# Causal mask of the score maxima added by VectorE instead of TensorE, and an earlier start of the first mixture tile

**Trace summary.** The page is one execution under the profiler, slowest core; times in us unless marked ns, Lnnn a source line. Parts: engine busy times, 40 slices in busy tenths (PEclk is TensorE's granted clock), DMA queues, the critical chain, the costliest instruction groups (busy, mean ns, idle before and its releaser), DMA issues. The chain is left out here.

```text
span 2432.3 us, 37243 instructions
## 1 busy us (share of the span) xinstructions
PE 2312.3 (95%) x13558; PEld 1015.2 (42%) x13660; DVE 1918.6 (79%) x4133; ACT 1433.0 (59%) x2820; POOL 276.1 (11%) x398
## 2 busy tenths in 40 slices
PE   5999999999999999999999999979899998999898
PEld 3543333333333433333333333332355554666354
DVE  4898989888988889998889888851377765788675
ACT  2326777777777776777777776756411111676553
POOL 4320000000000001000000000011111111000553
PEclk9988999999999999999999999989999998999999
DMA  5761210001101103200001000011112100000001
GB/s 154 241 201 44 56 34 23 12 1 34 34 5 33 34 20 88 55 23 12 12 12 51 1 6 6 6 32 32 41 28 54 28 26 1 1 1 1 1 27 44
DMA packets 93798, 91.99 MB, mean 38 GB/s; under 512 B 10528, under 2 KB 81072, under 8 KB 93616
## 3 DMA queue, kind: packets, MB, share of 16 engines
q1 hardware_dynamic: 93616, 89.62, 12.6%
HBM read 55.37 MB, written 33.82 MB: 37 GB/s over the span
## 5 line engine op out<-in xcount | busy, mean ns | idle before, releaser
L1062 ACT ACTIVATE pb<-ps 128x512 f32<-128x512 f32 (+3 forms) x2304 | 1088.2, 586 | 465.5 <-PE ps L1000 463.3
L1109 DVE TENSOR_REDUCE mx<-ps 128x1 f32<-128x512 f32 (+3 forms) x2176 | 1233.5, 634 | 152.7 <-PE ps L963 150.2
L1000 PE MATMUL ps<-qb,kb 98*128 98x512 bf16 (+3 forms) x2304 | 798.4, 365 | 12.7 <-ACT pb L1062 7.6
L963 PE MATMUL ps<-kb,qb 96*128 96x512 bf16 (+3 forms) x2176 | 753.3, 367 | 12.5 <-DVE mx L1109 10.2
L1015 PE MATMUL ps<-pb,vb 128*32 128x512 f32 (+2 forms) x4608 | 516.4, 566 | 0.8 <-POOL pb L1148 0.8
L1000 PEld LDWEIGHTS ps<-qb,kb 98*128 98x128 bf16 x2304 | 218.7, 97 | 390.9 <-ACT pb L1062 221.9
L963 PEld LDWEIGHTS ps<-kb,qb 96*128 96x128 bf16 x2176 | 207.5, 98 | 336.2 <-DVE mx L1109 189.5
L1148 POOL TENSOR_SCALAR_AFFINE_SELECT pb<-pb 128x512 f32<-128x512 f32 x128 | 81.2, 635 | 1437.5 <-ACT pb L1062 1437.5
L1015 PEld LDWEIGHTS ps<-pb,vb 128*32 128x32 f32 x4608 | 120.6, 109 | 238.3 <-issue 138.8
L627 PE MATMUL ps<-w_e,xt_c 128*128 128x512 f32 x256 | 117.3, 602 | 0.0
L627 PE MATMUL ps<-w_e,xt_d 128*128 128x512 f32 x256 | 114.6, 596 | 0.0
(11 more groups left out here) (264 smaller groups left out, 1859.4 us busy)
## 6 DMA issues: line engine op xcount, KB each, us to landing
qb<-q_parts SPq DMA_DIRECT2D x192, 64.0 KB, 2.5
kb<-k_parts SPq DMA_DIRECT2D x192, 64.0 KB, 2.8
v_ones<-v_a SPq DMA_DIRECT2D x8, 1024.0 KB, 5.7
vb<-v_ones SPq DMA_DIRECT2D x32, 256.0 KB, 3.4
attn_sums<-ob SPq DMA_DIRECT2D x32, 256.0 KB, 2.2
q_parts<-part SPq DMA_DIRECT2D x24, 256.0 KB, 3.6
k_parts<-part SPq DMA_DIRECT2D x24, 256.0 KB, 2.9
x_a<-in_L_attn_x SPq DMA_DIRECT2D x8, 512.0 KB, 3.9
```

The costliest lines, as they stand in the source:

```text
L963: pe.matmul(ps[:, bank, 0:wide], qb[0:KROWS, n % QSLOTS, j, s * P:(s + 1) * P], kb[g % 2][0:KROWS, j, b * T:b * T + wide], start=True, sto ...
L1000: pe.matmul(ps[:, u % SSLOTS, o:T], kb[g % 2][0:SROWS, j, c * P:(c + 1) * P], qb[0:SROWS, n % QSLOTS, j, o:T], start=True, stop=True).then ...
L1062: act.activation(pb[:, q % PSLOTS, j, o:T], ps[:, u % SSLOTS, o:T], ACT.Exp).then_inc(sem["probs"], 1)
L1109: dve.tensor_reduce(mx[:, n % 2, j, s, at:at + 1], ps[:, bank, 0:wide], AX, ALU.max).then_inc(sem["max_used"], 1)
```

**Timings so far.**

| | before |
|---|---|
| median of 3 runs | 2431.58 us (2431.51 to 2436.72) |
| profiled execution | 2433.99 us, span 2432.3 us |
| PE busy over the span | 2312.3 us (95%) |
| DVE busy | 1918.6 us (79%) |
| ACT busy | 1433.0 us (59%) |
| 150 to 1600 us (attention): PE, DVE, ACT busy of 1450 us | 1431.31, 1289.63, 1029.33 us |
| line 1112, DVE, reduce of a diagonal bank (128x4 out of 128x512) | 128 times, mean 686 ns |
| line 1109, DVE, reduce of one head's scores (128x1 out of 128x512 and narrower) | 2176 times, mean 634 ns |
| line 627, PE, expert matmuls (128x512, fp32) | 2 x 256 times, four a unit |

**Computes.**

```python
def attention(x, Wq, Wk, Wv, Wout):            # x: 1 x 4096 x 256, 16 heads of 16
    q, k, v = x @ Wq, x @ Wk, x @ Wv           # per head
    a = einsum('bqhd,bkhd->bhqk', q, k) / 4
    a = where(tril(ones), a, finfo.min)        # causal
    a = softmax(a, axis=-1)
    return einsum('blhe,hed->bld', einsum('bhqk,bkhd->bqhd', a, v), Wout)

def mixture(x, gate_w, gate_b, expert_w, expert_b):   # 8 experts, best 2 of each token
    logits = x @ gate_w.T + gate_b
    gate_score = softmax(where(in_top_2(logits), logits, -inf))
    return einsum('bseo,bse->bso', einsum('bsd,edo->bseo', x, expert_w) + expert_b, gate_score)

x = L0_attn_x
x = x + attention(layernorm(x), ...)
x = x + mixture(layernorm(x), ...)
x = x + nystrom_attention(layernorm(x), ...)   # 64 landmarks; not touched by the change
x = x + layernorm(x) @ sign(weight).T          # not touched
```

**Patch.** The diagonal unit goes. Each head's unit of the first pass now reaches over its diagonal block (widths 128, 256, 384 and 512 for the four rows of blocks, where it was 0, 128, 256 and 384), and VectorE adds the mask and takes the maximum in one `tensor_tensor_reduce`, which also writes the sum as bf16 to a small buffer. A tile has 16 units on its own block, as before (12 and 4 diagonal ones). Transfers of the first mixture tile are asked two tiles of the attention earlier, its work stands closer together behind the last maxima, and eight expert units, not four, lie between the last scores. Two groups of overlapping buffers are laid out anew, with one more wait before the first exponential.

```diff
-DIAGONAL = "d"
-MAXIMA = [u for n, t in enumerate(ORDER) for s in range(SUB)
-          for u in [(n, s, b, j) for b in range(t + 1) if b < t or s for j in range(G)] + [(n, s, DIAGONAL)]]
+MAXIMA = [(n, s, b, j) for n, t in enumerate(ORDER) for s in range(SUB) for b in range(t + 1) for j in range(G)]
...
+def max_width(n, s, b):
+    return T if b < ORDER[n] else (s + 1) * P
...                                  # in attend_order(), the model that lays out the order
-            if b == DIAGONAL:
-                wide, pe = T, start + 0.235 + G * P / 2400
-            else:
-                wide = T if b < ORDER[n] else s * P
-                pe = start + wide / 2400
+            wide = max_width(n, s, b)
+            pe = start + wide / 2400
...
+EARLY, EARLY_FROM, EARLY_STEP = 8, 52, 11
...                                  # in with_mix()
-    put = {last[first - 1]: [("mix", "weights")], last[first + 1]: [("mix", "den", 0)], last[first + 3]: [("mix", "in", 0)],
-           last[first + 4]: [("mix", "den", 1)]}
+    put = {last[first - 1]: [("mix", "weights")], last[first]: [("mix", "den", 0)], last[first + 1]: [("mix", "in", 0)],
+           last[first + 2]: [("mix", "den", 1)]}
     scores = [i for i, st in enumerate(order) if st[0] == "s" and i > ends]
-    early = [("mix", "in", 1)] + [("mix", "e", 0, n) for n in range(E // 2)]
-    for item, at in zip(start_items(0) + early, (2, 8, 28, 36, 40, 44, 56, 64, 74, 80, 96, 112, 128)):
+    early = [("mix", "in", 1)] + [("mix", "e", 0, n) for n in range(EARLY)]
+    for item, at in zip(start_items(0) + early, [1, 4, 14, 20, 23, 27, 34, 39, 43] + [EARLY_FROM + EARLY_STEP * n for n in range(EARLY)]):
         put.setdefault(scores[at], []).append(item)
...
+    mask_units = [u for u in ring if u[0] == "m" and u[3] == ORDER[u[1]]]
+    mask_no = {u: i for i, u in enumerate(mask_units)}
...
-        mx = sb("mx", [P, 2, G, SUB, 2 + NT - 1])
-        mask4 = sb("mask4", [P, G, P], BF16)
+        mx = sb("mx", [P, 2, G, SUB, NT])
+        own_mask = sb("own_mask", [P, T])
+        masked = sb("masked", [P, 2, T], BF16)
...                                  # TensorE
-                        wide = T if b < t else s * P
+                        wide = max_width(n, s, b)
...
-                    elif st[0] == DIAGONAL:
...
-                        pe.matmul(ps[:, bank, :], k.identb[:, :], mask4[:, :, :].rearrange("p j n -> p (j n)"), start=True, stop=False)
-                        for j in range(G):
-                            mm = pe.matmul(ps[:, bank, j * P:(j + 1) * P], qb[0:KROWS, n % QSLOTS, j, s * P:(s + 1) * P],
-                                           kb[g % 2][0:KROWS, j, t * T + s * P:t * T + (s + 1) * P], start=False, stop=(j == G - 1))
-                        mm.then_inc(sem["max_ps"], 1)
...                                  # ScalarE, ahead of the first exponential
                             act.wait_ge(sem["p3"], 4 * NT)
+                            act.wait_ge(sem["v_out"], 16 * (NT - 1))
...                                  # VectorE
-                for j in range(G):
-                    dve.tensor_copy(mask4[:, j, :], k.mask_qk[:, :]).then_inc(sem["mask"], 1)
-                ch.link(dve.memset(mx[:, :, :, 0, 1], MASKED))
+                dve.memset(own_mask[:, 0:T - P], 0.0).then_inc(sem["mask"], 1)
+                dve.tensor_copy(own_mask[:, T - P:T], k.mask_qk[:, :]).then_inc(sem["mask"], 1)
+                dve.wait_ge(sem["mask"], 2)
...
-                        dve.tensor_reduce(mx[:, n % 2, j, s, at:at + 1], ps[:, bank, 0:wide], AX, ALU.max).then_inc(sem["max_used"], 1)
-                    elif u[0] == DIAGONAL:
-                        s = u[2]
-                        dve.tensor_reduce(mx[:, n % 2, :, s, 0], ps[:, bank, :].rearrange("p (j n) -> p j n", j=G), AX,
-                                          ALU.max).then_inc(sem["max_used"], 1)
+                        if b < t:
+                            dve.tensor_reduce(to, ps[:, bank, 0:wide], AX, ALU.max).then_inc(sem["max_used"], 1)
+                        else:
+                            m = mask_no[u]
+                            if m >= 2:
+                                dve.wait_ge(sem["max_used"], ring_no[mask_units[m - 2]] + 1)
+                            dve.tensor_tensor_reduce(out=masked[:, m % 2, 0:wide], in0=ps[:, bank, 0:wide], in1=own_mask[:, T - wide:T], scale=1.0,
+                                                     scalar=MASKED, op0=ALU.add, op1=ALU.max, accum_out=to).then_inc(sem["max_used"], 1)
...                                  # in build(): the two groups of overlapping buffers, laid out anew
-            k.pb, k.kb1 = eb("pb", [P, PSLOTS, G, T]), eb("kb1", [P, G, N], BF16)
+            k.kb1, k.pb = eb("kb1", [P, G, N], BF16), eb("pb", [P, PSLOTS, G, T])
...
```

More of the change, by code:

```diff
@@ L331, in step @@
         for u in maxima[done:done + PER_STEP]:
-            order.append((DIAGONAL,) + u[:2] if u[2] == DIAGONAL else ("m",) + u)
+            order.append(("m",) + u)
         done += len(maxima[done:done + PER_STEP])
@@ L440, in attend_order @@
             n, s, b = u[:3]
-            if b == DIAGONAL:
-                wide, pe = T, start + 0.235 + G * P / 2400
-            else:
-                wide = T if b < ORDER[n] else s * P
-                pe = start + wide / 2400
+            wide = max_width(n, s, b)
+            pe = start + wide / 2400
             dve = max(dve, pe + HOP) + wide / 960 + 0.065
             m_free.append(dve + RELEASE)
-            if (s, b) == (SUB - 1, DIAGONAL):
+            if (s, b, u[3]) == (SUB - 1, ORDER[n], G - 1):
                 dve += 0.9
                 max_end[n] = dve
-            order.append((DIAGONAL if b == DIAGONAL else "m",) + (u[:2] if b == DIAGONAL else u))
+            order.append(("m",) + u)
             at["m"] += 1
@@ L505, in with_mix @@
     first = len(ORDER) - NT
-    ends = max(i for i, st in enumerate(order) if st[0] in ("m", "t", DIAGONAL))
-    put = {last[first - 1]: [("mix", "weights")], last[first + 1]: [("mix", "den", 0)], last[first + 3]: [("mix", "in", 0)],
-           last[first + 4]: [("mix", "den", 1)]}
+    ends = max(i for i, st in enumerate(order) if st[0] in ("m", "t"))
+    put = {last[first - 1]: [("mix", "weights")], last[first]: [("mix", "den", 0)], last[first + 1]: [("mix", "in", 0)],
+           last[first + 2]: [("mix", "den", 1)]}
     scores = [i for i, st in enumerate(order) if st[0] == "s" and i > ends]
-    early = [("mix", "in", 1)] + [("mix", "e", 0, n) for n in range(E // 2)]
-    for item, at in zip(start_items(0) + early, (2, 8, 28, 36, 40, 44, 56, 64, 74, 80, 96, 112, 128)):
+    early = [("mix", "in", 1)] + [("mix", "e", 0, n) for n in range(EARLY)]
+    for item, at in zip(start_items(0) + early, [1, 4, 14, 20, 23, 27, 34, 39, 43] + [EARLY_FROM + EARLY_STEP * n for n in range(EARLY)]):
         put.setdefault(scores[at], []).append(item)
@@ L754, in attend @@
     order = with_mix(project_order() + attend_order())
-    ring = [st for st in order if st[0] in ("m", "t", DIAGONAL)]
+    ring = [st for st in order if st[0] in ("m", "t")]
     ring_no = {u: i for i, u in enumerate(ring)}
+    mask_units = [u for u in ring if u[0] == "m" and u[3] == ORDER[u[1]]]
+    mask_no = {u: i for i, u in enumerate(mask_units)}
     tile_units = {}
@@ L905, in ring_bank @@
                     return RING + i % MSLOTS
-                seen_k, seen_v, masked = set(), set(), set()
+                seen_k, seen_v = set(), set()
                 def keys_here(g, i):
@@ L1106, in _ @@
                         s, b, j = u[2:]
-                        wide = T if b < t else s * P
-                        at = 2 + b if b < t else 1
-                        dve.tensor_reduce(mx[:, n % 2, j, s, at:at + 1], ps[:, bank, 0:wide], AX, ALU.max).then_inc(sem["max_used"], 1)
-                    elif u[0] == DIAGONAL:
-                        s = u[2]
-                        dve.tensor_reduce(mx[:, n % 2, :, s, 0], ps[:, bank, :].rearrange("p (j n) -> p j n", j=G), AX,
-                                          ALU.max).then_inc(sem["max_used"], 1)
-                        if s == SUB - 1:
+                        wide = max_width(n, s, b)
+                        to = mx[:, n % 2, j, s, b:b + 1]
+                        if b < t:
[6 more added lines that the diff above has]
+                                                     scalar=MASKED, op0=ALU.add, op1=ALU.max, accum_out=to).then_inc(sem["max_used"], 1)
+                        if (s, b, j) == (SUB - 1, t, G - 1):
                             dve.wait_ge(sem["max_used"], i + 1)
@@ L1117, in _ @@
                                 dve.wait_ge(sem["turned"], n - 1)
-                            ch.link(dve.tensor_reduce(nm[:, :, :], mx[:, n % 2, :, :, 0:2 + t], AX, ALU.max))
+                            ch.link(dve.tensor_reduce(nm[:, :, :], mx[:, n % 2, :, :, 0:1 + t], AX, ALU.max))
                             nms = nm[:, :, :].rearrange("p j s -> p s j")
```

(8 more changed lines are left out.)

**Estimate beforehand.** TensorE was taken to bound the attention (busy 1431 of 1450 us). Gains of 21 us (mask product), 15 us (out-projection stop) and 3.5 us (expert units) sum to 39.5 us, giving 2392 us, 8 in 10 between 2377 and 2413.

**After the run.** Change in run time: -0.32%.

| | before | after |
|---|---|---|
| median (12 runs each, the same chips) | 2437.06 us | 2428.24 us |
| ratio after / before, 95% interval | | 0.9968 [0.9955, 0.9981] |
| span of the profiled execution | 2432.3 us | 2420.4 us |
| PE, DVE, ACT busy | 2312.3, 1918.6, 1433.0 us | 2303.4, 1915.1, 1432.2 us |

A forecast was written before the change was run, and what follows sets the result against it.

The forecast's parts named there:

- the stop at the out-projection: At 1626, TensorE stands still 10.35 us for GpSimd's scaled first-mixture-tile sums; asking two tiles earlier gains 15 us.
- TensorE's time by starts as the price of the mask product: Diagonal units of the attention: dropping the mask product saves 0.22 us for each of 128, 28 us, 21 counted.
- VectorE's price for the mask: Attention maxima: 54 ns more for 512 instructions, 28 us, about twice with separate read-out; 160 us idle holds both.
- a slower kernel if it took twice as long: VectorE's maxima: tensor_tensor_reduce twice a reduction's time adds 246 us against 160 us idle, about 2490 us; slower 0.07.
- what the halved clock behind the stop costs: Behind the out-projection stop: granted clock 0.57 for 7 us, 3 us more lost, and some behind; within the 15 us.
- The second mixture tile's weight sums among the maxima: Transfers asked two attention tiles earlier: no cost counted for VectorE's part among the maxima.
- Four more expert units among the last scores: Among the last scores: four units take 7.6 us, TensorE is busy 95 of 105 us there; 3.5 us gain counted.

**Why the prediction was wrong.**

**Main cause.** The change has two parts: the mask moved from TensorE to VectorE, and the mixture work moved (transfers earlier, work closer together, eight expert units instead of four among the last scores). The time fell by 0.32%, 7.8 us, and not by 39.5 us, because the mask part was worth 11.9 us instead of 21 us, and the mixture part, counted at 18.5 us, lost 4.6 us. Timed alone, the mask part took 0.9951 [0.9934, 0.9967] of the time before, and the mixture part 1.0019 [1.0004, 1.0034], so its loss is between 1 and 8 us; the two add up to -7.3 us, near the 7.8 us of the whole change. Both kernels have the new layout of the buffers, which was not timed alone. In the mixture part the stop at the out-projection went, but a new stop among the maxima and a longer wait at the second mixture tile gave its gain back.

Below, the maxima of a tile are VectorE's reduction that ends the first pass of that attention tile (tiles 0 to 31), and the last copy is ScalarE's last output copy of the attention; each stretch between such points is read from one trace. Where kernels did the same work, such stretches agreed within 2 us before the last maxima and within 3 us behind them.

**TensorE's time by starts as the price of the mask product: mis-sized.** The prediction took 0.22 us for each of 128 mask products, 28 us, and counted 21 us of it. Between the maxima of tiles 3 and 23, where 80 of them lie (17.6 us), the mask part gave 9.5 us; with only the product left out of the kernel before, 3.9 us. The step that failed was the path: it read "TensorE is busy for 1431 of the 1450 us" as "TensorE alone sets the time". A busy span of 380 ns covers a start-to-start distance of 220 ns, so waits of some 0.1 us between matmuls don't show in it. In the timeline of the kernel before, scores go out in runs, one for VectorE and one for ScalarE in turn, 0.44 us a pair, while VectorE takes 0.60 us for its maximum from start to start and ScalarE 0.62 us by its busy time for an exponential; both catch up while TensorE sums values for 1.9 us. The reading that fits is that a run made shorter arrives sooner at full banks: between tiles 3 and 23 the idle time ahead of the weight loads of the exponentials' scores that ScalarE ended rose from 131.6 to 168.0 us with the product gone. That the missing time is this wait is read from the trace; no run made ScalarE faster to test it. The stretches with VectorE and ScalarE at 89% and 73% busy (921.5 and 755.2 of 1034.4 us) were not idle in the places where TensorE ran ahead. By the whole time the mask part alone and the kernel before without its mask product are alike (0.9951 and 0.9953 of before), 11 to 12 us of 28 us. Why the trace of the one has 9.5 us in that stretch and that of the other 3.9 us isn't settled. The waits for ScalarE go the same way (151.2 us with the mask part, 168.0 us with the product left out alone). The new instruction is no reason (plain reductions in its place take 1024.3 against 1025.8 us); one unit for each head instead of four heads in a bank (6368 weight loads there instead of 6608), and the order laid out anew for it, remain, and were not told apart.

**VectorE's price for the mask: over-priced, without effect.** The prediction gave the two-operand pass 54 ns more than a reduction, and feared twice that with a read-out, and a slower kernel if it took twice as long. It took 419 ns against 409 ns for 256 columns, and the read-out of 83 ns runs beside the next operation: from start to start 344 ns against 331 ns with plain reductions in its place, 13 ns more. VectorE was busy for 921.3 us between tiles 3 and 23, for 921.5 us before, and for 917.6 us with plain reductions; with them the kernel took as long (0.9969 [0.9960, 0.9978] of the time before, against 0.9968 with the masked ones).

**The stop at the out-projection: gone as forecast, but worth 8 us at most, not 15.** TensorE no longer waits 10.35 us for GpSimd. In the whole change with four expert units instead of eight, the way from the last maxima to the last copy of the attention fell from 118.9 to 110.8 us. Not all of these 8.1 us are the stop's: the second mixture tile's reciprocal has left this stretch too, and the whole change with it put back took 121.7 instead of 115.8 us there. What the stop alone gave was not measured; by these differences an estimate is 2 to 8 us. On the whole way from the maxima of tile 3 to the second mixture tile's transposes, the whole change with four expert units took 1547.6 us and the mask part alone 1542.7 us, so the mixture moves without the extra units gained nothing there on balance. The prediction added what the halved clock behind the stop costs. But the clock is halved for part of that stretch without the stop too. From the last maxima to the last copy, before and then in the whole change with four units (length, busy PE, PEld, DVE, ACT, POOL, granted clock, DMA),

```profile
1613.80:1732.60 118.80, 96.23 (x540) 33.56 (x532) 16.60 (x41) 70.16 (x160) 16.91 (x24) 0.90 0.12 35
```

```profile
1606.10:1716.90 110.80, 97.66 (x536) 32.34 (x528) 12.98 (x41) 70.25 (x160) 14.40 (x22) 0.91 0.08 23
```

have a mean granted clock of 0.90 and 0.91. And since the first tile's work now stands closer together, ScalarE comes to its normalisation before GpSimd has the offsets, as the timeline of after shows:

```profile
1615.61 2.07 ACT L131 ACTIVATE xn_c<-x_c,off_c,rstd_c 128x256 f32<-128x256 f32 x4 [2.96 <-POOL off_c L124]
1617.59 1.53 ACT L1052 ACTIVATE pb<-ps 128x512 f32<-128x512 f32 x3
1618.21 1.09 PE L989 MATMUL ps<-qb,kb 98*128 98x512 bf16 x2 [3.71 <-ACT pb L1052]
```

TensorE waits 3.71 us for banks there; in the kernel before the same place cost 2.36 us.

**The second mixture tile's weight sums among the maxima: put at nothing, without a reason.** The prediction counted no cost for asking the transfers earlier. But their item has a part on VectorE, which stops there for the transfer and a reciprocal of 3.34 us. The kernel before had one such item among the maxima (at 1489 us) and the second behind them; the change has both among them. With the second one moved behind the last maxima the stretch from tile 23 to tile 31 took 386.7 instead of 395.9 us: 9.2 us for a stop of 5.70 us of TensorE, with the clock at half for 10 us from the middle of the stop on. The windows of 20 us around it, in the whole change, and around the same place in the kernel with the item moved:

```profile
1536.00:1556.00 20.00, 14.16 (x82) 4.93 (x78) 14.87 (x30) 9.18 (x18) 1.00 (x2) 0.74 0.05 16
```

```profile
1534.00:1554.00 20.00, 19.82 (x134) 7.57 (x133) 18.56 (x49) 15.12 (x35) 1.27 (x2) 1.00 0.04 15
```

Not all of it was had by that move: 5.9 us came back among the last scores, at a lower mean clock (0.89 against 0.93), and 3.3 us were left in these traces; by the times (0.9951 [0.9932, 0.9969] of before, against 0.9968 [0.9955, 0.9981]) the two kernels aren't told apart.

**Four more expert units among the last scores: a gain of 3.5 us was forecast, the trace shows a loss of 4.3 us.** They do fit in partly: 5.0 us for about 7 us of products. But behind the attention they were what TensorE did while VectorE waited for the third mixture tile's weight sums, inverted them (3.34 us), and only then added the second tile and took its statistics. Without them TensorE waited 7.79 us instead of 2.43 us for the transposes' input. With the four units left behind the attention the wait was 2.44 us, and the same work done 4.3 us sooner (125.4 against 129.7 us from the last maxima to those transposes). By the times (0.9956 [0.9943, 0.9969] of before, against 0.9968 [0.9955, 0.9981]) the gain is not clear of noise. Some 3.5 us of the 7.79 us are the third tile's item: the second tile's out-projection was done by about 1725.5 us, its addition started at 1729.03 us, behind that reciprocal. That is an estimate from the starts; no run moved the item.

**What to carry to other kernels.**

Before work is moved ahead into a stretch that looks slack, ask what it hid where it stood: the wait that it covered comes up at its old place. An item that is a transfer on one queue and a wait on another engine must be placed by the engine that waits in order; give the wait a place later than the transfer, and behind any work on that engine which others need sooner. And where an engine shows 99% busy by pipelined durations, price a saving by starts and by the idle time between them, and take a product out alone before counting its whole length: here 28 us of mask products were taken out and 11.4 us came back.

**What the runs showed of the hardware that was not expected.**

- The read-out of VectorE's accumulator is recorded with 83 ns, but the next operation starts with it: masked maxima of 256 columns start 344 ns apart, plain reductions 331 ns. Mask and read-out together cost 13 ns, and at 512 columns too (611 against 598 ns).
- A stop of 5.70 us on TensorE cost 9.2 us: the granted clock stands at the lower of its two levels for 10 us (0.50 from 1545 to 1555 us, 1.00 in the 10 us before), 7 of them behind the stop, and there the products take 0.43 us from start to start where they take 0.22 us at the full clock. The Trainium skill, "TensorE: Matmul & The Clock Gate", section "Part 1: The HAM clock gate (the "warmup" mystery)", says that the throttled state is the default and activity releases the throttle; this case agrees (0.50 behind the stop, 0.99 again from 1555 us on, with TensorE at work).
- From the last maxima to the last copy the eight kernels run at a mean granted clock of 0.89 to 0.96. The whole change and its twin with plain reductions, which do the same work there, took 115.8 us at 0.93 and 118.5 us at 0.91: with the clock that stretch moves by some 3 us from one trace to the next.
